# A fused decoder layer: the router's position work moves one step later, the copy of x2 moves ahead of the minima, and the first tile table is made in three parts

### What does this kernel compute?

```python
# 1. causal self-attention with tanh cap, gates, projection; post-layernorm
x = layernorm(x + attn(x))           # 16 heads of 64: q @ k.T, 50*tanh(s/50), mask, softmax, @ v
# 2. cross attention to 77 rows of context, 16 heads of 8; post-layernorm
x = layernorm(x + xattn(ctx, ctx, x))
# 3. mixture of 8 experts, top 1, width 512; post-layernorm
logits = x @ Wr
probs  = softmax(logits, axis=-1)
chosen = argmax(probs, axis=-1)
p_max  = max(probs, axis=-1)
outs   = [gelu(x @ W1[e] + b1[e]) @ W2[e] + b2[e] for e in range(8)]
x = layernorm(x + p_max * outs[chosen])
```

### What was edited?

The places (TensorE) and positions (VectorE) of a group are taken out of the step of its last batch and put into the following one, up to step 32: the place matmuls behind the scores, the positions between xrecT and xattnT, the row ends between `masked` and `over_sums(1)`; the exponentials of the router move too. The copy of x2T comes before `minimum` and `shift`, the router's matmuls come behind `project_out`. From step 32 on the transpose of x2 comes earlier as well. The groups are now six of four, then two, four and two. The first tile table is for 19 tiles, takes the counts of the first 26 batches and is made in steps 29, 30 and 31. Only 8 tiles are loaded ahead of the writes of nobody's rows, which now cover 3 times 128 rows for each expert and start inside step 32.

```diff
 NT = 39
-N_FULL = 20
+N_FULL = 19
+TABLE_OF = 26
 NBUF = 8
...
 ROWS = 8
-GROUPS = tuple((4 * g, 4) for g in range(7)) + ((28, 3), (31, 1))
+GROUPS = tuple((4 * g, 4) for g in range(6)) + ((24, 2), (26, 4), (30, 2))
 GROUP_OF = {first + size - 1: (g, first, size) for g, (first, size) in enumerate(GROUPS)}
...
         ready = sent + count
-        if n - 2 in GROUP_OF:
-            waiting = n - 1
+        if n <= B and n - 3 in GROUP_OF:
+            waiting = n - 2
+        elif n == B + 1:
+            waiting = B
         plan[n] = (sent, ready, waiting if n >= B else ready)
...
 REST = range(FIRST_TICK + sum(c for _, c in DRAIN), NT)
-BEFORE_TAIL = TICKS[(B, "place")][0] + NBUF
+BEFORE_TAIL = NBUF
...
             for k in range(ROWS):
-                sp.wait_ge(scattered[k], 16 * (4 if k < 4 else 3))
+                sp.wait_ge(scattered[k], 16 * ((TABLE_OF - k + ROWS - 1) // ROWS))
             for j in range(BEFORE_TAIL):
...
             for e in range(NE):
-                end = sp.value_load(tail_i[0:1, e:e + 1], min_val=0, max_val=NE * REGION - 2 * P)
-                sp.dma_start(scratch[bass.ds(end, 2 * P), :].rearrange("(p k) d -> p k d", k=2),
+                end = sp.value_load(tail_i[0:1, e:e + 1], min_val=0, max_val=NE * REGION - 3 * P)
+                sp.dma_start(scratch[bass.ds(end, 3 * P), :].rearrange("(p k) d -> p k d", k=3),
                              nobody_row[:]).then_inc(tails_written, 16)
...
                     for b in range(first, end):
-                        if b == B - 1:
+                        if b == GROUPS[-1][0]:
                             pool.wait_ge(tails_written, 16 * (NE + 1))
...
+                def exped_router(last):
+                    g, first, size = GROUP_OF[last]
+                    act.wait_ge(one_hot_done, g + 1)
+                    nc.scalar.activation(r_exp[:, 0:size, :], r_low[:, 0:size, :], ACT.Exp).then_inc(r_exp_done, 1)
+                if n <= B and n - 3 in GROUP_OF:
+                    exped_router(n - 3)
...
                                        ps[0:S2, 2 + g, :].rearrange("p (h i) -> p h i", h=4)).then_inc(xpT_kept, 1)
-                if r in GROUP_OF:
-                    g, first, size = GROUP_OF[r]
-                    act.wait_ge(one_hot_done, g + 1)
-                    nc.scalar.activation(r_exp[:, 0:size, :], r_low[:, 0:size, :], ACT.Exp).then_inc(r_exp_done, 1)
+                if n > B and r in GROUP_OF:
+                    exped_router(r)
                 fill(n, "place")
...
+                def positions(last):
+                    g, first, size = GROUP_OF[last]
+                    k = slice(first % ROWS, first % ROWS + size)
+                    dve.wait_ge(place_ready, g + 1)
+                    G.link(dve.tensor_tensor(r_at[:, 0:size, :],
+                                             ps[:, 5, 2 * P:2 * P + size * NE].rearrange("p (b e) -> p b e", e=NE),
+                                             placed[:].unsqueeze(1).broadcast_to([P, size, NE]), ALU.add))
+                    dve.tensor_tensor(placed[:], ps[:, 5, 2 * P + 64:2 * P + 64 + NE], placed[:], ALU.add).then_inc(place_kept, 1)
+                    G.mark(dve.tensor_scalar(kept_rows[:, k, TOKEN], kept_rows[:, k, TOKEN], float(ROWS * P), None, ALU.add))
+                    dve.wait_ge(one_hot_done, g + 1)
+                    G.mark(dve.tensor_tensor(r_pos[:, 0:size, :], r_at[:, 0:size, :], one_hot[:, 0:size, :], ALU.mult))
+                def row_ends(last):
+                    g, first, size = GROUP_OF[last]
+                    k = slice(first % ROWS, first % ROWS + size)
+                    dve.wait_ge(r_exp_done, g + 1)
+                    G.mark(dve.tensor_reduce(r_sum[:, 0:size], r_exp[:, 0:size, :], AX.X, ALU.add))
+                    G.need()
+                    G.mark(dve.tensor_reduce(pos_f[:, 0:size], r_pos[:, 0:size, :], AX.X, ALU.add))
+                    G.mark(dve.reciprocal(kept_rows[:, k, PROB], r_sum[:, 0:size]))
+                    G.need()
+                    dve.tensor_copy(pos_i[:, k], pos_f[:, 0:size]).then_inc(row_done, 1)
+                    G.end()
...
                     dve.tensor_copy(xrecT[:], ps[:, 5, P:2 * P]).then_inc(xrecT_kept, 1)
+                if n <= B and n - 3 in GROUP_OF:
+                    positions(n - 3)
+                if n == B - 3:
+                    first_counts()
+                if n == B - 2:
+                    first_table()
+                if n == B - 1:
+                    first_done()
+                if has_r:
                     dve.wait_ge(xrecT_kept, r + 1)
...
                     dve.tensor_copy(x1T[:], ps[:, 4, 0:P]).then_inc(x1T_kept, 1)
+                if n == B:
+                    dve.wait_ge(place_kept, groups_before(B - 2))
+                    dve.tensor_copy(tail_i[:], placed[:]).then_inc(tail_done, 1)
                 fill(n, "sums")
...
                 fill(n, "scores_a")
+                if n <= B and n - 3 in GROUP_OF:
+                    row_ends(n - 3)
...
+                if has_r:
+                    at_least(dve, x2T_ready, r + 1)
+                    dve.tensor_copy(x2T[:, r % 4, :], ps[:, 2, 0:P]).then_inc(x2T_kept, 1)
...
-                if has_r:
-                    at_least(dve, x2T_ready, r + 1)
-                    dve.tensor_copy(x2T[:, r % 4, :], ps[:, 2, 0:P]).then_inc(x2T_kept, 1)
                 fill(n, "x2T")
...
                     G.need()
+                    dve.sem_inc(router_kept, 1)
                     G.link(dve.tensor_tensor(r_key[:, 0:size, :], r_same[:, 0:size, :], key, ALU.mult))
...
-                if r in GROUP_OF:
-                    dve.wait_ge(place_ready, g + 1)
-                    G.link(dve.tensor_tensor(r_at[:, 0:size, :],
-                                             ps[:, 5, P:P + size * NE].rearrange("p (b e) -> p b e", e=NE),
-                                             placed[:].unsqueeze(1).broadcast_to([P, size, NE]), ALU.add))
-                    dve.tensor_tensor(placed[:], ps[:, 5, 2 * P:2 * P + NE], placed[:], ALU.add).then_inc(place_kept, 1)
+                if n > B and r in GROUP_OF:
+                    positions(r)
...
-                if r in GROUP_OF:
-                    k = slice(first % ROWS, first % ROWS + size)
-                    dve.wait_ge(one_hot_done, g + 1)
-                    G.mark(dve.tensor_tensor(r_pos[:, 0:size, :], r_at[:, 0:size, :], one_hot[:, 0:size, :], ALU.mult))
-                    G.mark(dve.tensor_scalar(kept_rows[:, k, TOKEN], kept_rows[:, k, TOKEN], float(ROWS * P), None, ALU.add))
-                    dve.wait_ge(r_exp_done, g + 1)
-                    G.mark(dve.tensor_reduce(r_sum[:, 0:size], r_exp[:, 0:size, :], AX.X, ALU.add))
-                    G.need()
-                    G.mark(dve.tensor_reduce(pos_f[:, 0:size], r_pos[:, 0:size, :], AX.X, ALU.add))
-                    G.mark(dve.reciprocal(kept_rows[:, k, PROB], r_sum[:, 0:size]))
-                    G.need()
-                    dve.tensor_copy(pos_i[:, k], pos_f[:, 0:size]).then_inc(row_done, 1)
-                    G.end()
-                if isinstance(n, int) and n == B:
-                    dve.wait_ge(place_kept, groups_before(B - 1))
-                    dve.tensor_copy(tail_i[:], placed[:]).then_inc(tail_done, 1)
+                if n > B and r in GROUP_OF:
+                    row_ends(r)
                 fill(n, "place")
-                if n == B - 2:
-                    first_table()
...
-            def first_table():
-                dve.wait_ge(place_kept, groups_before(B - 4))
+            def first_counts():
+                dve.wait_ge(place_kept, groups_before(TABLE_OF))
                 T.link(dve.tensor_tensor(n_rows[:], placed[:], region_of[:], ALU.subtract))
...
                 T.mark(dve.tensor_scalar(jump[:], full[:], -float(P), float(REGION), ALU.mult, ALU.add))
-                T.link(dve.tensor_tensor_scan(full_end[:], ones[:, 0:NE], full[:], 0.0, ALU.mult, ALU.add))
+                T.mark(dve.tensor_tensor_scan(full_end[:], ones[:, 0:NE], full[:], 0.0, ALU.mult, ALU.add))
+            def first_table():
+                T.need()
                 table(full_end, None, 0, N_FULL)
+            def first_done():
...
+                def place(last):
+                    g, first, size = GROUP_OF[last]
+                    pe.wait_ge(one_hot_done, g + 1)
+                    at_least(pe, xrecT_kept, r + 1)
+                    marks = one_hot_b[:, :, :].rearrange("p b e -> p (b e)")
+                    mm(ps[:, 5, 2 * P:2 * P + size * NE], before_b[:], marks[:, 0:size * NE], start=True, stop=(size == 1))
+                    for b in range(1, size):
+                        mm(ps[:, 5, 2 * P + b * NE:2 * P + size * NE], ones_b[:], marks[:, 0:(size - b) * NE],
+                           start=False, stop=(b == size - 1))
+                    for b in range(size):
+                        last = mm(ps[:, 5, 2 * P + 64:2 * P + 64 + NE], ones_b[:], one_hot_b[:, b, :],
```

(50 more changed lines are left out.)

### Where does the old version spend its time?

One profiled execution on the slowest core, in us unless ns is written; L12 is line 12 of the kernel. 1 busy time (PEld: TensorE's weight loads), 2 busy tenths in 40 slices (PEclk: granted clock), 3 DMA queues, 4 the chain that ended last, 5 costly groups with the idle time before them and its releaser, 6 DMA issues.

```text
span 768.9 us, 19336 instructions
## 1 busy us (share of the span) xinstructions
PE 706.1 (92%) x6815; PEld 635.1 (83%) x6815; DVE 526.8 (69%) x1562; ACT 413.4 (54%) x865; POOL 254.7 (33%) x455
## 2 busy tenths in 40 slices
PE   5999998999899989998999899989998878777993
PEld 4888887888888888888888888888888767767993
DVE  2167777777777777777776777777776755666773
ACT  5666564665466646564666466546663423545551
POOL 2222221333133313331333233313332330364775
PEclk9999999999999999999999999999999967899997
DMA  8100000000000000000000000000000003363650
GB/s 228 47 7 14 7 14 6 18 10 18 10 18 11 17 10 18 11 17 11 17 11 17 11 17 11 18 10 18 10 11 10 18 9 97 91 185 116 187 168 18
DMA packets 34196, 29.61 MB, mean 39 GB/s; under 512 B 9529, under 2 KB 27689, under 8 KB 34104
## 3 DMA queue, kind: packets, MB, share of 16 engines
q1 hardware_dynamic: 26216, 13.89, 6.9%
q10 hardware_dynamic: 5616, 10.23, 4.8%
q0 software_dynamic: 2272, 4.27, 1.6%
HBM read 22.95 MB, written 5.87 MB: 37 GB/s over the span
## 4 chain that ended last, share of the span: by engine, by line
PE 84%; DVE 10%; issue 2%; ACT 2%; DMA 1%; POOL 0%; POOLq 0%; ACTq 0%; DVEq 0%; SPq 0%
PE ps L1215 15%; PE ps L1185 11%; PE ps L1224 9%; PE ps L1145 9%; PE ps L1234 8%; PE ps L1200 6%; PE ps L1260 4%; PE ps L1083 4%; PE ps L1097 4%; PE ps L1298 3%; PE ps L1329 3%; DVE logits L799 2%; DVE lowest L794 2%; PE ps L1338 1%; PE ps L1277 1%
## 5 line engine op out<-in xcount | busy, mean ns | idle before, releaser
L1215 PEld LDWEIGHTS ps<-v,probs 128*128 128x128 f32 x1024 | 124.5, 196 | 5.8 <-DVE attn L779 1.9
L1215 PE MATMUL ps<-v,probs 128*128 128x65 f32 x1024 | 124.9, 276 | 1.2 <-DVE attn L779 0.6
L649 ACT COPY v<-ps 128x512 f32<-128x512 f32 x64 | 37.8, 591 | 124.5 <-PE ps L1200 124.5
L411 POOL TENSOR_SCALAR_AFFINE_SELECT probs<-probs 128x512 f32<-128x512 f32 x128 | 78.3, 634 | 63.6 <-ACT probs L616 63.6
L537 POOL COPY xrec<-xrec 128x128 f32<-128x128 f32 x32 | 9.1, 286 | 255.1 <-DVE xrec L810 255.1
L610 ACT ACTIVATE probs<-ps 128x512 f32<-128x512 f32 x128 | 69.6, 596 | 36.9 <-PE ps L1145 36.9
L1185 PE MATMUL ps<-x_hi,w_hi 128*128 128x256 f32 x256 | 80.7, 315 | 9.5 <-DVE w_lo L1043 8.0
L1145 PE MATMUL ps<-qT,kT 64*128 64x128 f32 x1024 | 75.3, 287 | 0.6 <-ACT b1T L565 0.6
L1224 PEld LDWEIGHTS ps<-wout_sb,attnT 128*128 128x128 f32 x512 | 67.4, 211 | 8.2 <-ACT attnT L672 7.9
L616 ACT ACTIVATE probs<-probs 128x512 f32<-128x512 f32 x128 | 73.8, 633 | 0.0
L1224 PE MATMUL ps<-wout_sb,attnT 128*128 128x128 f32 x512 | 72.7, 301 | 0.1
(11 more groups left out here) (177 smaller groups left out, 1563.7 us busy)
## 6 DMA issues: line engine op xcount, KB each, us to landing
w<-in_W ACTq DMA_DIRECT2D x39, 256.0 KB
trow<-scratch SPq DMA_DIRECT2D x39, 66.0 KB, 2.1
xT_sb<-in_xT SPq DMA_DIRECT2D x16, 128.0 KB, 2.2
x_sb<-in_x SPq DMA_DIRECT2D x32, 64.0 KB, 1.9
w_sb<-in_W SPq DMA_DIRECT2D x4, 512.0 KB, 6.1
wqkv_sb<-in_w_qkv SPq DMA_DIRECT2D x3, 512.0 KB, 5.4
ctx_sb<-in_ctxT SPq DMA_DIRECT2D x32, 38.5 KB, 1.8
scratch<-nobody_row SPq DMA_DIRECT2D x8, 132.0 KB, 2.6
```

Source lines behind the costliest of these rows:

```text
L411: return pool.affine_select(out=out_ap, in_=in_ap, pattern=pattern, compare_op=op, fill=fill, base=base, channel_multiplier=cm)
L1215: last = mm(ps[:, w, k * HEAD_W:(k + 1) * HEAD_W], probs[g][:, k, :], v1[u][:, head_of(g, k), :], start=True, stop=True)
```

### How long did it take before?

| | before |
|---|---|
| time, median of 3 runs | 778.45 us (770.34 to 782.05) |
| the profiled execution's own time | 770.68 us |
| its span | 768.9 us |
| TensorE (PE) busy | 706.1 us, 92% of the span |
| VectorE (DVE) busy | 526.8 us, 69% |
| ScalarE (ACT) busy | 413.4 us, 54% |
| GpSimd (POOL) busy | 254.7 us, 33% |
| the chain that ended last | PE 84%, DVE 10%, issue 2%, ACT 2%, DMA 1% |
| mean granted clock of TensorE over the span | 0.96 of full speed |
| granted clock in the 4.7 to 5 us after the router's matmuls began, at 124.7, 202.0, 279.5, 357.2, 434.5, 512.0 and 590.3 us | 1.00, 0.66, 0.68, 0.77, 1.00, 0.66, 0.67 |

### What happened to the run time?

The edit saved 3.9% of the run time.

| | before | after |
|---|---|---|
| median | 777.99 us (770.34 to 782.05, 4 runs) | 744.85 us (742.98 to 746.64, 4 runs) |
| ratio, 95% interval | | 0.9605 (0.953 to 0.968) |
| the profiled execution's own time, and its span | 770.68 us, 768.9 us | 746.64 us, 744.9 us |
| PE busy | 706.1 us | 696.3 us |
| mean granted clock | 0.96 | 0.98 |

The two traces are 24.0 us apart in span, the medians 33.1 us. The profiled execution of before lies at the fast end of its own spread of 12 us, so the traces show less than the whole difference.

What follows compares the result with a forecast made beforehand. TensorE was taken to bound the kernel in nearly every step. The terms, 18 + 8 + 3 + 4 + 4 - 6 = 31 us, off a median of 778 us gave 747 us, between 734 and 763 us 8 times in 10.

Steps and rivals of the forecast that it cites:

- The router's waits gone, 18 us: Router's matmuls waiting for the x2T copy: eight waits, 18.9 us, should go nearly whole through both moves, saving 18 us.
- The clock, 8 us: Stretches of lowered clock after the router's waits: about 1.6 us each at five of the seven, so 8 us saved.
- The table off the end of step 30, 3 us: End of step 30, where TensorE waited 4.2 us: first table made in parts that fit into gaps, saving about 3 us.
- the clock of step 31, 4 us: Step 31, run at 0.55 over 24.4 us: half of the possible 8 us taken as saved, 4 us.
- The 1 us that the prediction put on step 29's end: End of step 29: 1 us saved, as the first table is no longer made in one piece at step 30's end.
- Step 32, 3.7 us of wait and 3 us of clock: Step 32: the longest router wait, 3.7 us, removed, and some 3 us more from 11 us run at 0.69 after it.
- Given back, 6 us: Row ends before the second normalisation, some 0.5 us, with positions before xattnT 0.8 us on each of seven steps: 6 us lost.
- the sum of 31: Whole kernel: total predicted saving, 18 + 8 + 3 + 4 + 4 - 6 = 31 us.

### Why was the prediction right in time, and which of its steps missed?

**The main cause.** TensorE waited for a small copy of x2T on VectorE that stood behind four long operations (two minima, two shifts of the cross attention's scores), which TensorE needed later. With that copy alone moved ahead of them, the kernel took 754.52 us beside 774.6 us, 20.1 us less (ratio 0.9742, where the whole change has 0.9605). With the first tile table also taken off the end of step 30 and spread over three steps it took 747.73 us beside 775.03 us, 27.3 us less (0.9644). The prediction of 747 us named both; 744.85 us were measured for the whole change, beside 777.99 us.

**The router's waits gone, 18 us: right for seven of the eight, and for one half of the reason only.** All eight, 18.9 us, are gone from the list of waits; the eighth, in step 32, was replaced by another (below). The prediction gave the credit to both moves, the copy ahead of the minima and the router's matmuls behind the output projection. Either one takes the wait away: with the copy put back late and the matmuls left late they did not wait either. The copy alone brought a group's step from 21.45 or 23.1 us to 19.67 us. The matmuls' move was a loss once the copy was early: the changed kernel with the matmuls put back ahead took 739.43 us (ratio 0.9538). Behind the projection their result comes later, VectorE idles 1.00 us for it, its sums and its copies of xprobsT are late, and TensorE waits 0.54 us at the end of each step with a full group. The whole change is therefore slower than the copy alone in the middle of the kernel: 507.30 us for steps 2 to 28, with the copy alone 502.16 us, and 500.51 us for the changed kernel with the matmuls put back ahead.

**The clock, 8 us: right.** In the kernel before, a group's step took 21.45 us when the granted clock stayed at 1.00 after the wait of 2.17 us, and 23.05 to 23.36 us in the five steps where it was 0.66 to 0.77 for the next 5 us: about 1.65 us each, 8 us in all. (The 3 us more that were put on step 32 are told below.) In the changed kernel it is 1.00 behind the router's matmuls of all six full groups up to step 25. The two levels are 1.2 and 2.4 GHz. The page "TensorE: Matmul & The Clock Gate" of the Trainium skill (Part 1, what's actually happening) says that "the default state is throttled, and activity releases the throttle". The trace agrees: behind the router's matmuls at 201.21 us the clock was 0.50 from 203.2 to 206.2 us, TensorE busy throughout, and 1.00 from 206.2 us on. Elsewhere the return took longer (last section).

**The table off the end of step 30, 3 us, and the clock of step 31, 4 us: right, the clock sized low.** With the table in one piece again the changed kernel waited 4.50 us ahead of step 31 and not 0.94, and ran it at 0.62, in 27.24 us and not 20.81; steps 29 to 31 took 66.59 us, not 56.64, and the kernel 750.93 us (0.9678). So the wait was worth 3.6 us and the clock 6.4 us in that trace; two of that kernel's four runs were 7 us faster than the traced one, at a higher mean clock, and have no trace. The 1 us that the prediction put on step 29's end was small: that step holds no group any more, takes 17.91 us and not 23.36, and leaves the clock at 1.00. Some of this only moved, since step 31 holds a group now.

**Step 32, 3.7 us of wait and 3 us of clock: missed.** Step 32 fell by 1.2 us only, from 32.94 to 31.79 us, and the rest of the kernel grew by as much: from the start of step 32 to the end it took 123.0 us before and 123.1 us after. The prediction took the wait as removed and did not ask what VectorE does next. The wait of 3.65 us for x2T became one of 3.15 us for a tile's transposed rows (xeT), whose copy still stood behind the same minima and shifts, and a wait of 2.67 us came at the start of the step, behind the group that now ends in step 31. The clock over the step was 0.79, lower than the 0.90 before. How much of the step is the wait at its start is open: with the router's matmuls ahead that wait was 0.94 us and the step took 28.64 us, but with the copy late the wait was 2.68 us and the step took 29.23 us, and in both the rest took 93.6 us, not 91.3.

**Given back, 6 us: near in size, wrong in place.** The prediction put 0.5 us on each step behind a group, at the second normalisation, behind the row ends, and with the positions ahead of xattnT 0.8 us in all. At the normalisation 0.15 us was lost, at xattnT nothing. The step behind a group takes 18.71 us, 0.48 us more than one without; 0.29 us of it are the place matmuls (434.75 to 435.04 us in one such step). As much again is the wait of 0.54 us in the group's own step, which comes from the router's matmuls and not from the row ends. The move of the places itself was a gain with the matmuls where the change has them: with places and positions back in the group's step the kernel took 751.86 us (0.9702), TensorE waiting 1.1 us for the one-hot rows (the marks of the chosen expert).

**Not in the prediction: 0.12 us in every step.** The transposes of the cross attention's probabilities also wait for the copy of x2T, as both use one PSUM bank. With the early copy each step without a group takes 18.23 us and not 18.35, over the 27 steps some 3 us. The changed kernel with the late copy took 749.88 us (0.9675), though the router's matmuls did not wait in it.

**Luck in the total.** The terms were all read in one trace of the kernel before, whose execution took 770.68 us, and were then taken off a median of 778 us. From trace to trace the kernel gained 24.0 us, 7 us less than the sum of 31, about what was put on step 32. That 747 came within 2.2 us of the measured median is owed to a median gain of 33.1 us, 9 us of which no trace shows.

**What stays open.** The profiled execution of before was at the fast end of a spread of 12 us, and its other runs have no trace. In seven later runs of the same kernel the slower ones had the lower mean granted clock: 0.968 at 771.40 us, 0.952 and 0.955 at 777.24 and 778.84 us. That the clock fell more often in the runs of 778 and 782 us is therefore likely, and not shown. The new groups were not run alone, nor the earlier transpose of x2 from step 32 on, nor the wider writes of nobody's rows. The first 55 us differ by 3 us between traces of kernels that do the same work there (54.29 to 58.13 us over eight traces), with no known cause.

### What carries over to other kernels?

When an engine waits for a short operation of another, look at what stands ahead of that operation in its engine's list: here moving the short one first gave 20.1 us where the whole restructuring gave 33.1, and a deeper restructuring should be measured against that one edit. Moving the consumer later as well can cost: once its input was early, the later consumer made its own readers late, 6.8 us over steps 2 to 28. Price a wait of TensorE with the clock behind it, and follow the engine that made it wait to its next customer before counting the wait as gone.

### What did the runs show of the hardware?

A wait of TensorE of 2.17 us was followed by a fall of the granted clock in five of seven cases, and in the kernel with places in the group's own step one of 1.14 us was, in one of six full groups. A longer wait need not be: behind one of 3.10 us ahead of step 33 in the kernel before, the clock was 1.00 for the next 7 us.

What a fall costs differed by step. In the steps with a full group, which still hold all projections, the clock was back at 1.00 within 6 us of the router's matmuls, with 1.65 us lost. In steps 30 and 31, where projections are missing, it stayed low for far longer. With the copy and the table moved, step 30 took 23.82 us at 0.71 behind a wait of 1.91 us, where the changed kernel needed 17.92 us at 1.00. Step 31 ran at 0.55 to 0.62 behind waits of 4.2 to 4.5 us, and at 0.90 behind one of 0.94 us. That the missing projections are the reason is not shown. TensorE was not idle while the clock was low, as in step 30 of the kernel with the copy alone (PE busy first, the granted clock third from the end):

```profile
585.00:590.00 5.00, 5.00 (x27) 4.88 (x30) 1.86 (x7) 0.00 (x0) 1.48 (x4) 0.50 0.13 22
```

So a fallen clock is to be priced by the step that follows, and not by one figure for all.
